# Two causal attentions rebuilt: projections in one PSUM ring with the score fills, heads in groups of 8, output normalised by token

**Profile.** The page is one execution under the profiler, slowest core; times in us unless marked ns, Lnnn a source line. Parts: engine busy times, 40 slices in busy tenths (PEclk is TensorE's granted clock), DMA queues, the critical chain, the costliest instruction groups (busy, mean ns, idle before and its releaser), DMA issues.

```text
span 1599.5 us, 21206 instructions
## 1 busy us (share of the span) xinstructions
PE 1311.1 (82%) x8500; PEld 634.3 (40%) x8500; DVE 1048.7 (66%) x1329; ACT 510.5 (32%) x886; POOL 658.2 (41%) x492
## 2 busy tenths in 40 slices
PE   7689999987478688984687879798999998968458
PEld 3345444542123233421232335343555443436454
DVE  3278864566999998559999984526788454004743
ACT  2025554213544443035444431010455521111111
POOL 6110111410899997008999983131011144001203
PEclk9889999998589889976998999898999999978558
DMA  6933111302300000123000004034511120665001
GB/s 210 179 60 50 29 28 28 85 25 75 165 13 7 13 7 14 33 90 142 14 7 13 0 14 97 0 73 94 93 29 29 27 94 7 111 112 82 10 3 53
DMA packets 78305, 88.64 MB, mean 55 GB/s; under 512 B 15968, under 2 KB 59840, under 8 KB 76032
## 3 DMA queue, kind: packets, MB, share of 16 engines
q1 hardware_dynamic: 77440, 86.90, 23.4%
q0 software_dynamic: 768, 0.39, 0.1%
HBM read 62.79 MB, written 15.70 MB: 49 GB/s over the span
## 4 chain that ended last, share of the span: by engine, by line
PE 41%; POOL 25%; DVE 18%; issue 6%; DMA 6%; ACT 2%; SPq 2%; DVEq 0%; ACTq 0%; POOLq 0%
POOL arena L1011 11%; DVE nmf L458 6%; POOL Wg L1011 5%; PE PS L384 4%; POOL arena L983 4%; PE PS L367 4%; PE PS L864 3%; PE PS L843 3%; PE PS L696 3%; PE PS L338 3%; PE PS L574 3%; PE PS L311 3%; PE PS L1208 3%; DMA heads_qkv<-arena 2%; POOL Wg L983 2%
## 5 line engine op out<-in xcount | busy, mean ns | idle before, releaser
L439 ACT ACTIVATE arena<-PS 128x1024 f32<-128x1024 f32 (+3 forms) x256 | 174.6, 703 | 150.1 <-PE PS L369 149.7
L458 DVE TENSOR_REDUCE nmf<-PS 128x1 f32<-128x384 f32 (+3 forms) x352 | 199.8, 632 | 32.8 <-PE PS L340 32.7
L894 PE MATMUL PS<-arena,ident 128*128 128x512 f32 x336 | 173.7, 654 | 50.5 <-POOL arena L983 50.5
L1011 POOL TENSOR_TENSOR arena<-arena 128x1024 f32<-128x1024 f32 x84 | 196.0, 2358 | 2.2 <-DVE arena L1086 1.4
L964 ACT ACTIVATE PS<-arena 128x511 f32<-128x511 f32 x256 | 165.7, 679 | 50.0 <-DVE arena L1097 29.9
L894 PE MATMUL PS<-Wg,ident 128*128 128x512 f32 x176 | 99.7, 709 | 76.4 <-DVE Wg L1101 39.9
L338 PE MATMUL PS<-arena 96*128 96x384 bf16 (+3 forms) x512 | 130.7, 312 | 26.8 <-DMA arena<-split_q 14.7
L1097 DVE TENSOR_TENSOR_SCAN PS<-PS,arena 128x1024 f32<-128x1024 f32 x54 | 123.3, 2284 | 10.4 <-POOL arena L1011 8.0
L367 PE MATMUL PS<-arena 99*128 99x256 bf16 (+3 forms) x512 | 124.1, 301 | 4.2 <-ACT arena L439 4.1
L894 PEld LDWEIGHTS PS<-arena,ident 128*128 128x128 f32 x336 | 68.2, 209 | 149.2 <-issue 78.3
L843 PE MATMUL PS<-XT,arena 128*128 128x512 f32 x256 | 123.6, 598 | 0.0
(11 more groups left out here) (173 smaller groups left out, 2306.7 us busy)
## 6 DMA issues: line engine op xcount, KB each, us to landing
arena<-bc_dram SPq DMA_DIRECT2D x16, 1024.0 KB, 11.7
arena<-split_q SPq DMA_DIRECT2D x96, 128.0 KB, 5.8
arena<-arena SPq DMA_DIRECT2D x256, 32.0 KB, 2.0
arena<-in_m_win SPq DMA_DIRECT2D x32, 256.0 KB, 2.6
split_q<-arena SPq DMA_DIRECT2D x16, 384.0 KB, 5.7
heads_qkv<-arena SPq DMA_DIRECT2D x24, 256.0 KB, 3.6
arena<-heads_qkv SPq DMA_DIRECT2D x12, 512.0 KB, 9.6
X<-in_x SPq DMA_DIRECT2D x4, 512.0 KB, 5.8
```

The source lines that it names most:

```text
L439: nc.scalar.activation(PT[:, v % 2, 2 * pair:2 * pair + 2, 0:w], PS[:, 2 + u % 2 * 2:4 + u % 2 * 2, 0:w], ACT.Exp, scale=SCALE).then_inc(m ...
L458: red = nc.vector.tensor_reduce(nmf[:, qt, h:h + n], PS[:, ABANKS[a % NA], 0:n * (qt + 1) * P].rearrange("p (h n) -> p h n", h=n), AX.X, A ...
L894: last = nc.tensor.matmul(PS[:, 4 + k % 2, :], ident[:, :], chunk_buffer(q)[:, e, :], start=False, stop=c == NCH - 1 and e == 1)
L1011: nc.gpsimd.tensor_tensor(chunk_buffer(q), dtu[:, k % 2, :].unsqueeze(1).broadcast_to([P, 2, SEQ]), Bbc[:, 2 * c:2 * c + 2, :], ALU.mult). ...
```

**Old kernel.**

| what | before |
|---|---|
| median of 3 runs | 1603.7 us (1602.39 to 1607.17) |
| the profiled execution: time, span | 1601.7 us, 1599.5 us |
| busy in the span: PE, DVE, ACT, POOL | 1311.1, 1048.7, 510.5, 658.2 us |
| mean granted TensorE clock | 0.895 of full speed |
| 0 to 20 us: PE busy, DMA share, GB/s | 9.16 us, 0.92, 318 |
| 40 to 60 us: PE busy, DMA share, GB/s | 16.68 us, 1.10, 178 |
| 60 to 80 us: PE busy, granted clock, DMA share, GB/s | 8.52 us, 0.66, 0.87, 179 |
| 80 to 100 us: PE, DVE, ACT, POOL busy, granted clock | 15.91, 17.14, 0.00, 1.58 us, 0.77 |
| 120 to 140 us: PE, DVE, ACT, POOL busy | 19.49, 16.77, 10.13, 0.00 us |
| 240 to 260 us: PE, DVE, ACT, POOL busy | 19.29, 9.40, 9.14, 1.28 us |
| `split_q<-arena`: transfers, KB each, issue to landing | x16, 384.0 KB, 5.7 us |
| `arena<-split_q`: transfers, KB each, issue to landing | x96, 128.0 KB, 5.8 us |

**Computes.**

```python
def _L0_attn_a_ref(x, wq, wk, wv, wo):        # x is the normalised stream, 2 x 512 x 512
    q = (x @ wq).reshape(b, s, NH, HD)         # NH = 32, HD = 16
    k = (x @ wk).reshape(b, s, NKV, HD)        # NKV = 8 (1 in the second attention)
    v = (x @ wv).reshape(b, s, NKV, HD)
    k = jnp.repeat(k, NREP, axis=2)
    v = jnp.repeat(v, NREP, axis=2)
    scores = jnp.einsum('bihd,bjhd->bhij', q, k) * SCALE
    causal = jnp.tril(jnp.ones((s, s), dtype=bool))
    scores = jnp.where(causal, scores, jnp.finfo(scores.dtype).min)
    attn = jax.nn.softmax(scores, axis=-1)
    out = jnp.einsum('bhij,bjhd->bihd', attn, v)
    return out.reshape(b, s, NH * HD) @ wo
```

**Patch.**

- The projections go in the order k, four q of batch 0, k, four q of batch 1. They take their PSUM banks from the same ring of three as the fills. Six come first, the other four stand between the fills of group 0 and all ahead of the first `st`.
- Groups are of 8 heads (8 groups). In the loop the steps of the ring run a group and 6 units ahead; `nmt` of a group follows its last fill.
- The split parts are written one by one, as each is made, into a layout that is read back with one transfer for K and three for Q. Three `spl` buffers take the place of two. A group of batch 0 waits only for its own 8 heads.
- In the first attention the first half of x is loaded first, then `wk` and `wq` in quarters; the second half of x comes between, and the output and feed-forward weights after all split transfers. LayerNorm and transposes of tiles 4 to 7 move behind the first projections.
- The output is copied from PSUM by ScalarE, transposed by TensorE (`tq`, four heads at a time), inverted and multiplied by VectorE with tokens on the partitions, and transposed back by TensorE (`tb`). `rden`, `norm`, `den` and their transfers are gone.
- The four operations that split the maxima move from VectorE to GpSimd. The ones of K are written by GpSimd in pieces between the projections.

The core of the diff (lines that follow from these are left out):

```diff
-        o_raw = at(35840, 2048).rearrange("p (r n) -> p r n", r=4)
-        den = at(2048, 1024).rearrange("p (r n) -> p r n", r=2)
+        o_raw = at(35840, 1024).rearrange("p (r n) -> p r n", r=2)
+        On = at(36864, 1024).rearrange("p (r q n) -> p r q n", r=2, q=NTB)
...
+        GH = 8
+        GROUPS = BATCH * HEADS // GH
+        nmf = sb("nmf", [P, 2, 4, GH])
+        nmr = sb("nmr", [P, 4, GH])
+        nm3 = sb("nm3", [P, 2, 4, 3, GH], BF16)
+        rden = sb("rden", [P, 2, NTB, 4])
...
+        spl = at(31744, 768 * SPL).bitcast(BF16).rearrange("p (r k n) -> p r k n", r=SPL, k=3)
...
+        NF = len(FILLS)
+        PROJ = [("k", 0, 0)] + [("q", m, 0) for m in range(KC)] + [("k", 0, 1)] + [("q", m, 1) for m in range(KC)]
+        NPJ = len(PROJ)
+        PER = GH // 4 * 8
+        UNITS = GROUPS * PER
+        LEAD = 6
+        OUT_AT = {80: 0, 90: 1, 100: 2, 110: 3}
...
         def attention_steps():
+            steps = [("proj", i) for i in range(6)]
+            ahead = [("fill", g, f) if f < NF else ("nmt", g) for g in range(GROUPS) for f in range(NF + 1)]
+            done = NF + 1
+            steps += ahead[:4] + [("proj", 6)] + ahead[4:10] + [("proj", 7)] + ahead[10:16] + [("v", 0)] + ahead[16:NF]
+            steps += [("proj", 8), ahead[NF], ("v", 1), ("proj", 9)]
+            for u in range(UNITS):
+                want = min(len(ahead), NF + 1 + -(-(u + LEAD) * (NF + 1) // PER))
+                steps.append(("st", u))
+                if u % 2 and u >= 3:
+                    v = (u - 3) // 2
+                    steps.append(("pv", v))
+                    if v >= 5 and v % 4 == 1:
+                        steps.append(("tq", v // 4 - 1))
+                    if v >= 11 and v % 8 == 3:
+                        steps.append(("tb", v // 8 - 1))
+                steps += ahead[done:want]
+                done = max(done, want)
+                if u in OUT_AT:
+                    steps.append(("out", OUT_AT[u]))
+            c = UNITS // 16 - 1
+            steps += [("pv", UNITS // 2 - 1), ("early", NTB), ("tq", 2 * c + 1), ("early", NTB + 1), ("tb", c)]
+            steps += [("early", NTB + 2), ("early", NTB + 3), ("next", 0)]
             steps += [("out", NTB + t) for t in range(NTB)]
             return steps
...
-        RING = [x for x in STEPS if x[0] in ("fill", "nmt", "out")]
+        RING = [x for x in STEPS if x[0] in ("proj", "fill", "nmt", "tq", "tb", "out")]
...
+        def attention_sp(sp, s, later):
...
+            def parts(i):
                 kind, mm, b = PROJ[i]
+                rows = kv * HD if kind == "k" else P
+                tok = slice(b * SEQ, b * SEQ + SEQ)
+                for level, made in enumerate((m["hi"], m["mid"], m["lo"])):
+                    sp.wait_ge(made, i + 1)
+                    for c in K_COPIES[level] if kind == "k" else (level,):
+                        dst = split_k[s][:, c, :, tok] if kind == "k" else split_q[s][HPC * mm:HPC * mm + HPC, c, :, tok]
+                        sp.dma_start(dst, spl[0:rows, i % SPL, level, :]).then_inc(m["spl_out"][i % SPL], DMA)
+            def copies_back(i):
+                kind, mm, b = PROJ[i]
+                tok = slice(b * SEQ, b * SEQ + SEQ)
+                sp.wait_ge(m["spl_out"][i % SPL], split_written(i))
                 if kind == "k":
+                    sp.dma_start(K6[0:96, 0:kv, tok], split_k[s][:, :, :, tok].rearrange("g c d n -> (c d) g n")
+                                 ).then_inc(m["back_k"][b], DMA)
                     return
                 if i == 2:
                     sp.wait_ge(xt_ready, NT * s + NT)
+                for row, copies in Q_ROWS:
+                    src = split_q[s][HPC * mm:HPC * mm + HPC, 0:copies, :, tok].rearrange("h c d n -> (c d) h n")
+                    sp.dma_start(Q6[row:row + HD * copies, HPC * mm:HPC * mm + HPC, tok], src).then_inc(m["back_q"][mm if b == 0 else KC], DMA)
+            for i in range(NPJ):
+                parts(i)
+                if i:
+                    copies_back(i - 1)
+            copies_back(NPJ - 1)
+            later()
...
+                    if kind == "k":
+                        pe.wait_ge(m["wk"], DMA)
+                    elif s == ATTN_A:
+                        pe.wait_ge(m["wq"][mm], DMA)
+                    else:
+                        pe.wait_ge(m["wq"][0], KC * DMA)
+                    pe.wait_ge(xt_ready, NT * s + (NTB if b == 0 and (i < 2 or s == ATTN_A) else NT))
                     w = a_wk_sb[:, :, 0:kv * HD] if kind == "k" else a_wq_sb[:, :, mm * P:mm * P + P]
+                    if a >= NA:
+                        pe.wait_ge(m["ring"], a - NA + 1)
                     for k in range(KC):
+                        last = nc.tensor.matmul(PS[0:w.shape[2], ABANKS[a % NA], :], w[:, k, :], XT[:, k, b * SEQ:b * SEQ + SEQ],
                                                 start=k == 0, stop=k == KC - 1)
...
+                    if f == 0:
+                        if g * GH % HEADS == 0:
+                            pe.wait_ge(m["back_k"][b], DMA)
+                        if b == 0:
+                            pe.wait_ge(m["back_q"][h0 // HPC], DMA * len(Q_ROWS))
+                        else:
+                            pe.wait_ge(m["back_q"][KC], DMA * len(Q_ROWS) * KC)
+                    pe.wait_ge(m["ring"], a - NA + 1)
...
+                elif step[0] == "tq":
+                    i = step[1]
+                    a = ring_of(step)
+                    pe.wait_ge(m["ring"], a - NA + 1)
+                    pe.wait_ge(m["o_sb"], i + 1)
+                    for qt in range(NTB):
+                        last = nc.tensor.transpose(PS[:, ABANKS[a % NA], qt * P:qt * P + P], o_raw[:, i % 2, qt * P:qt * P + P], ident[:, :])
+                    last.then_inc(m["fill"], 1)
+                elif step[0] == "tb":
+                    c = step[1]
+                    a = ring_of(step)
+                    pe.wait_ge(m["ring"], max(a - NA, ring_of(("tq", 2 * c + 1))) + 1)
+                    for qt in range(NTB):
+                        last = nc.tensor.transpose(PS[:, ABANKS[a % NA], qt * P:qt * P + P], On[:, c % 2, qt, :], ident[:, :])
+                    last.then_inc(m["fill"], 1)
...
+                elif step[0] == "pv" and step[1] % 4 == 3:
+                    i = step[1] // 4
+                    act.wait_ge(m["pv"], step[1] + 1)
+                    if i >= 2:
+                        act.wait_ge(m["fill"], ring_of(("tq", i - 2)) + 1)
+                    nc.scalar.copy(o_raw[:, i % 2, :], PS[:, OB, :]).then_inc(m["o_sb"], 1)
...
+                elif step[0] == "tq":
+                    i = step[1]
+                    a = ring_of(step)
+                    dve.wait_ge(m["fill"], a + 1)
+                    o = PS[:, ABANKS[a % NA], :].rearrange("p (q j d) -> p q j d", q=NTB, j=4)
+                    own.done(nc.vector.reciprocal(rden[:, i % 2, :, :], o[:, :, :, HD]))
+                    nc.vector.tensor_tensor(On[:, i // 2 % 2, :, 64 * (i % 2):64 * (i % 2) + 64].rearrange("p q (j d) -> p q j d", j=4), o[:, :, :, 0:HD],
+                                            rden[:, i % 2, :, :].unsqueeze(3).broadcast_to([P, NTB, 4, HD]), ALU.mult
+                                            ).then_inc(m["ring"], 1)
...
+                elif step[0] == "tb":
+                    c = step[1]
+                    a = ring_of(step)
+                    b = c // KC
+                    dve.wait_ge(m["fill"], a + 1)
+                    if c == 0:
+                        for i in range(NPJ - SPL, NPJ):
+                            dve.wait_ge(m["spl_out"][i % SPL], split_written(i))
+                        dve.wait_ge(m["lo"], NPJ)
+                    nc.vector.tensor_copy(OT[:, c % KC, b * SEQ:b * SEQ + SEQ], PS[:, ABANKS[a % NA], :]).then_inc(m["ring"], 1)
...
+                elif step[0] == "fill" and step[2] == NF - 1:
+                    g = step[1]
+                    r = g % 2
+                    pool.wait_ge(m["ring"], ring_of(step) + 1)
+                    if g >= 2:
+                        pool.wait_ge(m["fill"], ring_of(("nmt", g - 2)) + 1)
+                    own.done(nc.gpsimd.tensor_copy(nm3[:, r, :, 0, :], nmf[:, r, :, :]))
+                    own.done(nc.gpsimd.tensor_tensor(nmr[:, :, :], nmf[:, r, :, :], nm3[:, r, :, 0, :], ALU.subtract))
+                    own.done(nc.gpsimd.tensor_copy(nm3[:, r, :, 1, :], nmr[:, :, :]))
+                    nc.gpsimd.tensor_tensor(nm3[:, r, :, 2, :], nmr[:, :, :], nm3[:, r, :, 1, :], ALU.subtract).then_inc(m["nm3"], 1)
...
+        def attention_weights(sp, s, wq, wk, wv):
+            sp.dma_start(a_wk_sb[:, :, 0:kw], wk.rearrange("(k p) n -> p k n", p=P)).then_inc(am[s]["wk"], DMA)
+            for mm in range(KC):
+                sp.dma_start(a_wq_sb[:, :, mm * P:mm * P + P], wq[:, mm * P:mm * P + P].rearrange("(k p) n -> p k n", p=P)
+                             ).then_inc(am[s]["wq"][mm if s == ATTN_A else 0], DMA)
```

(113 more changed lines are left out.)

143 lines of the change are left out of this document (60 added, 83 removed).

**Effect.** The edit cost 2.0% of the run time.

The kernel after takes 1636.1 us (median of 4 runs, 1634.04 to 1639.9) against 1603.05 us before: ratio 1.0205, 95% interval 1.0174 to 1.0235. It is 33 us slower where 50 us faster was forecast.

What follows compares the result with a forecast made beforehand. The prediction took TensorE to wait in both attentions' starts and nearly fill their loops. Starts gain 42 + 27 us, loops cost 26, and 7 more may be hidden: 50 us gained, so 1554 us, range 1532 to 1578.

Steps and rivals of the forecast that it cites:

- The start of the first attention: Before the first attention's loop: projections and first fills overlap, first unit near 65 us instead of about 106.4, 42 us gained.
- The start of the second attention: From the second attention's first projection to its first unit: about 50 us instead of 77, 27 us gained.
- That the wait would be there: In each loop, the transpose of maxima waits for four GpSimd operations: 1.3 us TensorE idle at seven groups, 9 us.
- The transposes of the output: In each attention's loop, TensorE gets 96 more transposes, at 0.45 us for four: 11 us added.
- The relief of VectorE: In each loop, VectorE loses 28 us of reciprocals that sometimes hold up the ring: some 8 us taken back.
- The fills in the loop: In each attention's loop, TensorE gets 13 more fills than before: about 3 us added.
- The sum: Whole kernel: 42 + 27 us gained in the starts less 26 in the loops, 43 us; with 7 more, 50 us.
- hidden in the last part: The loops' growth may be partly hidden by their latency-bound last part: some 7 us more gained.
- hidden transfers: At the end of each loop, transfers are hidden: worth 1 to 2 us.
- The way to be slower that the prediction named: Shared in-order ring stalls TensorE at transposes of maxima and output, some 40 us per loop: 1615 us; chance of slower 0.03.

**Why the prediction was wrong.**

**The main cause.** The rebuilt attentions are slower because in their loops TensorE is sent to transpose each group's row maxima one unit behind the group's last fill, where they aren't ready yet; before it was three units behind. It walks its list in order, so it stands idle for up to 1.95 us at each of seven groups per attention, 13.4 us in all, and behind two of the seven the granted clock falls as well (0.72 and 0.73 over 6 us), which costs some 3 us more per loop (an estimate from these stretches). With that transpose alone moved one unit and two fills later the kernel took 1600.75 us against 1636.1 us, the time of before; the wait fell to 0.5 us and the first loop from 196.4 to 178.8 us. That one placement is worth 35 us, more than the whole slowdown of 33 us. The starts that the change shortened, and the other work that it put on TensorE, about cancel.

The forecast of 1554 us missed by 82 us, and that one wait is the smaller part of it. By the trace some 43 us are missing in the two starts and 38 us are too much in the two loops, as the next paragraphs say.

**The start of the first attention, the largest miss.** The step was that ten projections at 3.5 us, V, the transposes and the first 22 fills cost TensorE about 50 us and that everything else overlaps with them, so that from a first projection near 13 us the first unit starts near 65 us, a gain of 42 us. It started at 93.0 us, 12.8 us earlier than before. Both halves of the step failed. TensorE's own work was sized too small: it was busy 61.3 us, 41.7 of them in the projections (the trace of before already had 5.46 us for one projection here and 8.80 us for two; the 3.5 us are of the second attention). And it stood idle for 18.8 us, for the forecast had added up TensorE's work and the transfers, and not the order of the engines in between. LayerNorm of tiles 4 to 7 stood on VectorE and GpSimd behind the split of projections 1 and 2 (counted from 0), and 11.1 us of the idle are waits for the inputs of the transposes; with LayerNorm ahead on those two engines the first unit started at 78.9 us and the kernel took 1621.72 us, 14.4 us less (10.2 us of idle and 3.9 us of TensorE's busy time, at clock 0.97 in place of 0.91). The rest is read from the trace alone: projections 6 to 8 and the maxima of the first group alternate in the ring of three banks (3.69 us of projection, then ScalarE's copy, VectorE's subtraction and up to 2.2 us of maxima before the next), and the transfer of the first maxima is issued by GpSimd behind the split of projection 8 and lands 5.3 us later, where the median of such transfers is 1.7 us.

**The start of the second attention.** Forecast was a gain of 27 us, with 50 us from the first projection to the first unit in place of 77. Measured are 13.3 us: 76.2 us passed from its first projection (1049.6 us) to the first unit before, 62.9 us (1066.7 to 1129.6) after. Here the overlap came out nearly as forecast, and the work did not: TensorE was idle for only 4.1 us, but busy for 58.8 us, 39.4 in the projections and 19.4 in V, transposes and fills where 35 and 15 were put. A part of it is the clock, 0.71 over the last 23.6 us: two projections take 5.2 us each there, and 3.5 to 3.7 us ahead of it. What TensorE's work would have come to at full clock isn't shown.

**That the wait would be there.** The prediction saw the wait for the maxima in the loop, and gave it 1.3 us at each of seven groups, 9 us per attention. It measured 1.95 us at six of them, 13.4 us per attention, and 17.6 and 16.1 us per loop with what follows it. The four small operations were sized about right (1.14 us from first start to last end). Left out were what comes ahead of them, the end of the last maxima (0.6 us of idle), and the step to TensorE (0.14 us), and the slower clock behind some of the waits. The clock is the part that no sum of durations at full clock contains. The Trainium skill ("TensorE: Matmul & The Clock Gate", "HAM oscillation — how this bites in real kernels") warns of idle gaps in the midst of matmul work, longer ones than these. The runs agree in kind, and here the shorter ones cost clock too: 0.97 over the first loop with waits of up to 1.95 us, 0.93 with waits of up to 2.7 us, 0.99 to 1.00 with waits of at most 1.13 us.

**The transposes of the output.** Forecast 11 us per attention from 0.45 us for four; four take 0.60 us in the loop, so 24 sets are 14.4 us. That they cost was right, but at first hidden: with the old output path alone the kernel took 1635.23 us, no less, because VectorE's long reciprocals (0.94 us) then stood ahead of the last maxima, the waits grew to 18.1 us and the clock fell to 0.93. With the maxima transposed later as well it took 1587.34 us, 13.4 us less than with the later maxima alone. The net cost of the new output path is thus 6.7 us per attention (9.0 and 9.8 us in the loops alone), where the forecast had 3 (11 less the 8 of the next paragraph), and it shows only when nothing ahead of it waits.

**The relief of VectorE.** Forecast to give back 8 us per loop. There was less to give back: in before TensorE waited for VectorE for 2.8 + 1.4 = 4.2 us in the first loop, and was idle for 6.6 us in all. VectorE's busy time in the first loop fell by only 4.8 us (118.4 to 113.7), and it was not what the new loop waited for most. That it is no bound shows in the fastest variant, where VectorE was busy for 129.6 us in a loop of 170.2 us. That the four small operations went to GpSimd mattered little: back on VectorE, with the transpose in its new place, the kernel took 1633.12 us.

**The fills in the loop.** The prediction had 13 fills more per loop for about 3 us. The step lists have 22 more (154 in place of 132) and four more transposes of maxima; 6.2 and 5.2 us are left for them when the other two causes are out.

**The sum.** Forecast -69 us in the starts and +26 us in the loops; the trace has -12.8 and -13.3 us in the starts, -2.9 us between the attentions, and +63.9 us in the loops. Another 7 us were to be hidden in the last part, and 1 to 2 us per loop in hidden transfers; from the last `pv` to the end both kernels take 310 us, and no run shows either gain. Taken out in this order, the first loop's 32.8 us are 17.6 for the place of the maxima, 9.0 for the output path and 6.2 for what is left; the second's 31.1 us are 16.1, 9.8 and 5.2. The way to be slower that the prediction named was TensorE held up in the shared order at every transpose of maxima and of output, some 40 us per loop. Half of it happened: TensorE waited at the maxima, 13.4 us, and for no transpose of output; the loops grew by 32 us with the added work, and the starts gained 26 us in place of the 69 that this way had counted on. It was given 3 chances in 100.

**What to carry to other kernels.**

Where an engine that nearly fills its stage runs an in-order list, look at each new step for what it needs and count the whole chain to it, from the last producer's start over every small operation and step between engines; then place it where that chain has ended and its own consumer still has time. Count that an idle gap of TensorE can cost more than its length, by rows of the same kernel after such gaps, and look at several of them, since they differ. Price a step by rows of the stretch in which it will stand: the same projection took from 3.5 to 5.5 us, depending on where it stood. And a start that is to overlap isn't the sum of its busiest engine: walk the lists of the helpers too, as work put behind something in their order comes late even when its data are there.

**What the runs showed of the hardware that was not expected.**

Idle gaps of 1.95 us, in a loop in which TensorE was busy for 181.2 of 196.8 us, were followed by a lower granted clock in some cases and not in others: 0.79 and 0.68 in the 6 us behind one, with a `pv` of 1.87 us in place of 1.00, and 1.00 behind the next of the same length. What decides between them is open. The places where TensorE waits for the maxima, two loops of each profiled execution:

| kernel | waits there | clock below 1.00 in the 6 us from the transpose on |
|---|---|---|
| before | 0.48 us | 0 of 6 places |
| transpose two fills later | none, 0.51 us at the last of each loop | 0 of 14 |
| the same, with the old output path | up to 1.13 us | 0 of 14 |
| split of the maxima on VectorE | 1.3 to 1.64 us | 5 of 14 |
| after | 1.6 to 1.95 us | 4 of 14 |
| LayerNorm of the first attention ahead | 1.6 to 1.95 us | 6 of 14 |
| old output path | 1.9 to 2.69 us | 12 of 14 |

The clock also fell with shorter waits. In the second attention's start of after TensorE's waits were 1.0 us at most; it was busy for 7.86 of the 10 us from 1096 us on, and from 1109 to 1115 us the granted clock was 0.50.

And removing 88 of 1621 TensorE records saved 1 to 2 us per loop and nothing that the kernel's time shows, since TensorE's busy time at the lower clock and its longer waits made up for them.
